# The second attention's query and key rows made from one dense projection per chunk and spread through DRAM; the first norm scaled by ScalarE

**Profile.** How to read it: one execution, slowest core, us unless ns; L and a number is a source line. 1 busy time by engine, 2 the same in 40 slices (tenths; PEclk the granted TensorE clock), 3 DMA queues, 4 the chain that set the end, 5 groups by cost and what they waited for, 6 DMA issues and landing times. The chain is left out here.

```text
span 617.3 us, 12093 instructions
## 1 busy us (share of the span) xinstructions
PE 547.7 (89%) x4033; PEld 412.8 (67%) x4033; DVE 459.6 (74%) x1084; ACT 345.1 (56%) x581; POOL 379.1 (61%) x362
## 2 busy tenths in 40 slices
PE   4578988868999999999769998998878999999996
PEld 3456665647888888887435565654557888888884
DVE  4878659867789798568557777788767688796664
ACT  3334464445555555655446777775656555555553
POOL 4676886535666766777837667754136566666664
PEclk9789999999999999999869999998989999999999
DMA  7020200042333424432000000000032344444341
GB/s 185 8 78 2 79 2 2 8 82 82 108 96 126 125 89 122 99 117 52 1 1 2 2 3 2 1 2 1 4 95 89 105 108 139 103 134 127 93 146 31
DMA packets 33864, 40.88 MB, mean 66 GB/s; under 512 B 4994, under 2 KB 17299, under 8 KB 33811
## 3 DMA queue, kind: packets, MB, share of 16 engines
q1 hardware_dynamic: 30704, 39.73, 22.8%
q10 hardware_dynamic: 3106, 0.48, 0.4%
HBM read 38.88 MB, written 1.31 MB: 65 GB/s over the span
## 5 line engine op out<-in xcount | busy, mean ns | idle before, releaser
L559 POOL TENSOR_TENSOR KS<-PT,QS 128x512 fp32r<-128x512 f32 x144 | 185.9, 1292 | 124.3 <-ACT QS L737 115.3
L732 ACT ACTIVATE bank<-bank 128x512 f32<-128x512 f32 x128 | 74.5, 582 | 109.5 <-PE bank L757 109.1
L1454 DVE TENSOR_TENSOR PT<-CS,bank 128x512 f32<-128x512 f32 x128 | 87.5, 683 | 51.1 <-PE bank L757 50.6
L755 PE MATMUL bank<-XH,WH 128*128 128x512 f32 (+1 forms) x288 | 115.4, 401 | 0.8 <-DVE PT L1332 0.8
L757 PE MATMUL bank<-XH,WL 128*128 128x512 f32 (+1 forms) x288 | 113.3, 393 | 0.0
L756 PE MATMUL bank<-XL,WH 128*128 128x512 f32 (+1 forms) x288 | 113.0, 393 | 0.0
L1352 DVE TENSOR_REDUCE MEXP<-bank 128x4 f32<-128x1024 f32 x64 | 78.2, 1222 | 31.9 <-PE bank L864 31.1
L1459 DVE TENSOR_TENSOR PT<-PT,bank 128x512 f32<-128x512 f32 x128 | 88.0, 687 | 10.2 <-ACT bank L732 2.4
L737 ACT ACTIVATE QS<-PT 128x512 fp32r<-128x512 f32 x144 | 90.0, 625 | 5.7 <-DVE PT L1459 5.3
L660 ACT ACTIVATE PT<-bank 128x1024 f32<-128x1024 f32 x64 | 65.4, 1022 | 35.3 <-PE bank L898 35.0
L921 PE MATMUL bank<-PT,V 128*32 128x256 f32 (+1 forms) x1024 | 65.6, 376 | 2.1 <-POOL PT L505 1.3
(11 more groups left out here) (175 smaller groups left out, 937.8 us busy)
## 6 DMA issues: line engine op xcount, KB each, us to landing
CS<-combine_rows SPq DMA_DIRECT2D x128, 256.0 KB, 3.2
out_dram<-X SPq DMA_DIRECT2D x4, 256.0 KB, 3.7
stage<-in_L_ffn_gate_w_dram SPq DMA_DIRECT2D x5, 192.0 KB, 2.6
stage<-in_L_ffn_up_w_dram SPq DMA_DIRECT2D x5, 192.0 KB, 3.0
stage<-in_L_ffn_down_w_dram SPq DMA_DIRECT2D x5, 192.0 KB, 3.8
X<-in_L_attn_a_x_dram SPq DMA_DIRECT2D x1, 768.0 KB, 7.5
X<-in_L_attn_a_x_dram SPq DMA_DIRECT2D x1, 256.0 KB, 3.0
combine_rows<-CB SPq DMA_DIRECT2D x8, 32.0 KB, 2.2
```

The source lines that it names most:

```text
L559: pool.tensor_tensor(GL[:, (u - 1) % 3, :], GG[:, (u - 1) % 3, :], GH[:, (u - 1) % 3, :].bitcast(f32), ALU.subtract).then_inc(F.gl, 1)
L732: act.activation(TH[:, u, :] if u < SHARED else G[u % 3][:, :], G[u % 3][:, :], ACT.Silu).then_inc(F.th, 1)
L755: pe.matmul(out, wh, vh, start=start, stop=False)
L1454: dve.tensor_tensor(ab, CS[:, e % CBUFS, :], U[u % 3][:, :], ALU.mult).then_inc(F.b, 1)
```

**Starting point.**

- time, median of 3 runs: 620.72 us (618.37 to 622.65)
- the profiled execution: 619.04 us, span 617.3 us
- TensorE (PE) busy: 547.7 us, 89% of the span
- VectorE (DVE) busy: 459.6 us, 74%
- ScalarE (ACT) busy: 345.1 us, 56%
- GpSimd (POOL) busy: 379.1 us, 61%
- VectorE, four norm operations `XN<-X` at 19.51: 4.51 us
- VectorE maxima, queries with maxima (second attention): 1.22 us, 0.41 us each
- ScalarE exponential, biased rows (second attention): 1.02 us, 0.69 us each
- ScalarE table load at 122.78, first expert layer: 1.28 us
- TensorE's granted clock from 300 to 320 us, and from 340 to 360 us: 0.70, 1.00

**Reference program.**

```
x = x + linear_attention(layernorm(x))   # 16 heads of 8; phi = elu + 1, causal; Wq, Wk, Wv, Wo, bo
x = x + experts(layernorm(x))            # 16 experts, top 4 of 2 of 4 groups, and 2 shared
x = x + softmax_attention(layernorm(x))  # 16 heads of 8; qkv = x @ Wqkv.T + bqkv
x = x + experts(layernorm(x))            # the same weights as above

# softmax_attention
scores = q @ k.T / sqrt(8)
out = (softmax(scores) @ v) @ Wo.T + bo
```

**Change tried.** In the second attention each chunk has one projection for q and one for k, both of 128 dense rows (16 heads of 8). They run in slots 2 and 4 of the chunk before, behind the value product, and the projection for the values in slot 5. ScalarE writes the biased result twice: as high half (HP) and in full (PHI). GpSimd subtracts to give the low half. The sync engine's queue writes these rows to a DRAM tensor, head by head in the order high, low, copy and a constant part, and reads them back as QS and KS for each head group. The slots start at 2 in place of 0, as slots 0 and 1 held only projections. The late units move with them. The first norm of chunks 1 to 3 is applied by ScalarE with a scale and a shift, the shift from GpSimd. GpSimd's zeroing of the second V buffer is spread over four slots, weight pieces are split two slots later, and two small activations ask for ScalarE's tables ahead of their use. The setup of weights and bias columns handles one copy of each head in place of three. CB's loads use one set of semaphores for both expert layers.

```diff
-        PIECE_SLOTS = [5, 7, 13, 15, 21, 23]
+        PIECE_SLOTS = [7, 9, 15, 17, 23, 25]
-        NORM0_APPLY = {3: 1, 6: 2, 10: 3}
+        NORM0_SCALE = {3: 1, 6: 2, 10: 3}
-        FIRST_SLOT = [0, 0]
+        FIRST_SLOT = [0, 2]
+        PROJECTION_SLOT = {2: 0, 4: 1}
-        LATE_UNITS = {0: (0, 1), 2: (2,), 3: (3, 4, 5), 4: (6, 7, 8, 9, 10), 5: (11, 12, 13, 14), 6: (15, 16), 7: (17,)}
+        LATE_UNITS = {2: (0, 1), 3: (2,), 4: (3, 4, 5), 5: (6, 7, 8, 9), 6: (10, 11, 12), 7: (13, 14), 8: (15, 16), 9: (17,)}
...
         # sync
+            def spread_rows(c):
+
+                A, r = AT[1], c % 2
+                for w in range(2):
+                    sp.wait_ge(A.px, 2 * c + w + 1)
+                    for part in (0, 1 + w):
+                        sp.dma_start(spread[w, r, :, part, :, :], HP[:, w, :].bitcast(f32)).then_inc(A.qw, 16)
+                    sp.wait_ge(A.lo, 2 * c + w + 1)
+                    sp.dma_start(spread[w, r, :, 2 - w, :, :], PHI[:, w, :]).then_inc(A.qw, 16)
+                sp.wait_ge(A.qw, 16 * (4 + 6 * (c + 1)))
+                for j in range(HG):
+                    if c:
+                        sp.wait_ge(A.s2[LAST_PAIR], 2 * (SLOTS * (c - 1) + 2 * j + 2))
+                    elif j:
+                        sp.wait_ge(FF[0].d, UNITS * CHUNKS - 3 + j)
+                    for w, t in enumerate((QS, KS)):
+                        sp.dma_start(t[:, j, :].bitcast(f32),
+                                     spread[w, r, HG * j:HG * (j + 1)].rearrange("h s c t -> (h s c) t"))\
+                          .then_inc(A.qr[j], 16)
...
         # gpsimd
+            def first_shift(c):
+                pool.wait_ge(LN[0].rs, c + 1)
+                pool.tensor_tensor(RM[:, :], MV0[:, c * CT:(c + 1) * CT, 0], RS0[:, c * CT:(c + 1) * CT],
+                                   ALU.mult).then_inc(LN[0].nb, 1)
+                pool.wait_ge(LN[0].nb, 2 * c - 1)
+                pool.wait_ge(LN[0].xn, c)
+                pool.tensor_tensor(NB[:, :], RM[:, :], NEG[:, :], ALU.mult).then_inc(LN[0].nb, 1)
...
-            def rows_high(p):
-                b = p % BPC
-                pool.wait_ge(AT[1].px, p + 1)
-                pool.tensor_tensor(HP[:, p % 2, :], PHI[:, p % 2, :], HEADS[:, 2 - b:3 - b].broadcast_to([P, CHUNK]),
-                                   ALU.mult).then_inc(AT[1].hp, 1)
...
+            def rows_low(c, w):
+                pool.wait_ge(AT[1].px, 2 * c + w + 1)
+                pool.tensor_tensor(PHI[:, w, :].bitcast(f32r), PHI[:, w, :], HP[:, w, :].bitcast(f32),
+                                   ALU.subtract).then_inc(AT[1].lo, 1)
...
         # scalar
+            def first_scale(c):
+                act.wait_ge(LN[0].nb, 2 * c)
+                act.wait_ge(LN[0].xt, c)
+                for t in range(CT):
+                    j = c * CT + t
+                    i = act.activation(XN[:, t, :], X[:, j, :], ACT.Identity, bias=NB[:, t:t + 1], scale=RS0[:, j:j + 1])
+                i.then_inc(LN[0].xn, 1)
...
-                act.activation(PHI[:, p % 2, :], bank[:, :], ACT.Identity, bias=BIAS[:, 4 * b + j:4 * b + j + 1])\
-                   .then_inc(AT[1].px, 1)
+            def biased_rows(c, w, bank):
+
+                act.wait_ge(AT[1].pj, 2 * c + w + 1)
+                if c:
+                    act.wait_ge(AT[1].qw, 16 * (4 + 6 * c))
+                act.activation(HP[:, w, :], bank[:, :], ACT.Identity, bias=BIAS[:, w:w + 1])
+                act.activation(PHI[:, w, :], bank[:, :], ACT.Identity, bias=BIAS[:, w:w + 1]).then_inc(AT[1].px, 1)
...
+                    if n == 27:
+                        act.activation(scratch[:, :], NEG[:, 0:1], ACT.Silu)
...
+                    if n == 3:
+                        act.activation(scratch[:, :], NEG[:, 0:1], ACT.Exp)
                     probabilities(1, n - 4)
                     output()
-                    if n + 2 < ITEMS:
-                        biased_rows(n + 2, PJ)
+                    if g - 1 in PROJECTION_SLOT and c + 1 < CHUNKS:
+                        biased_rows(c + 1, PROJECTION_SLOT[g - 1], PJ)
                     probabilities(0, n - 3)
...
         # tensor
-                w = slice(P * j, P * (j + 1))
-                three(bank[:, :], QKH[:, b, w], QKL[:, b, w], ch(XH, cc, CHUNK), ch(XL, cc, CHUNK)).then_inc(AT[1].pj, 1)
+                three(bank[:, :], QKH[:, w, :], QKL[:, w, :], ch(XH, c, CHUNK), ch(XL, c, CHUNK)).then_inc(AT[1].pj, 1)
...
-                    if x == 0:
-                        pe.wait_ge(A.qs, i // 2 * 2 + 2)
+                    if x == 0 and b == 0:
+                        pe.wait_ge(A.qr[j], 32 * (cc + 1))
...
-                    if n + 2 < ITEMS:
-                        projection(n + 2, PJ)
                     scores(1, n - 2)
                     scores_less_maxima(0, n - 3)
                     values_product(n - 4)
-                    if g == 1 and 0 < c < CHUNKS:
-                        values(1, c, MT)
+                    if g in PROJECTION_SLOT and c + 1 < CHUNKS:
+                        projection(c + 1, PROJECTION_SLOT[g], PJ)
+                    if g == 5 and c + 1 < CHUNKS:
+                        pe.wait_ge(A.px, 2 * c + 4)
+                        values(1, c + 1, PJ)
...
         # vector
-                if n in NORM0_APPLY:
-                    first_apply(NORM0_APPLY[n])
```

More of the change, by code:

```diff
@@ L59, in __init__ @@
             self.px = sem(prefix + "px")
-            self.hp = sem(prefix + "hp")
-            self.qs = sem(prefix + "qs")
+            self.lo = sem(prefix + "lo")
+            self.qw = sem(prefix + "qw")
+            self.qr = [sem(f"{prefix}qr{j}") for j in range(4)]
             self.mt = sem(prefix + "mt")
@@ L70, with __init__ @@
 class ExpertSems:
-    def __init__(self, sem, prefix):
+    def __init__(self, sem, prefix, rows):
         self.g = sem(prefix + "g")
@@ L76, in __init__ @@
         self.cr = sem(prefix + "cr")
-        self.cl = [sem(f"{prefix}cl{i}") for i in range(CBUFS)]
+        self.cl = rows
         self.th = sem(prefix + "th")
@@ L164, in hybrid_block @@
         nat = stage[:, 0, :, :, :].rearrange("p a b c -> p (a b) c")
-        QKR = [OTT[:, :].rearrange("p (h c) -> p h c", c=32), XS[:, :].rearrange("p (h c) -> p h c", c=32)]
-        QKH = sb("QKH", [P, 2, H * 32], f32r)
-        QKL = sb("QKL", [P, 2, H * 32], f32r)
+        QKR = [OTT[:, 0:DM], XS[:, 0:DM]]
+        QKH = sb("QKH", [P, 2, DM], f32r)
+        QKL = sb("QKL", [P, 2, DM], f32r)
         WQH = sb("WQH", [P, 2, DM], f32r)
@@ L176, in hybrid_block @@
         BROW = OTS[0:1, 0:3 * DM]
-        SROW = CB[0:1, 0:2 * H * 32].rearrange("p (w x) -> p w x", w=2)
-        BIAS = sb("BIAS", [P, 2 * HG])
+        SROW = CB[0:1, 0:2 * DM].rearrange("p (w x) -> p w x", w=2)
+        BIAS = sb("BIAS", [P, 2])
+        EIGHTH = sb("EIGHTH", [P, 1])
         HEADS = sb("HEADS", [P, HG])
@@ L263, in hybrid_block @@
         s_out = sem("stored")
-        LN = [NormSems(sem, f"ln{k}_", k % 2) for k in range(4)]
+        LN = [NormSems(sem, f"ln{k}_", k != 2) for k in range(4)]
         AT = [AttentionSems(sem, f"at{k}_", k) for k in range(2)]
-        FF = [ExpertSems(sem, f"ff{k}_") for k in range(2)]
+        s_row_buffer = [sem(f"combine_row{i}_loaded") for i in range(CBUFS)]
+        FF = [ExpertSems(sem, f"ff{k}_", s_row_buffer) for k in range(2)]
         def ch(t, c, n):
@@ L378, in _ @@
                 piece(p)
+            sp.wait_ge(s_pc, 10)
+            for r in range(2):
+                for w, t in enumerate((QS, KS)):
+                    sp.dma_start(spread[w, r, :, 3, :, :], t[:, 0, :].bitcast(f32)).then_inc(AT[1].qw, 16)
+            def spread_rows(c):
[12 more added lines that the diff above has]
+                        sp.wait_ge(FF[0].d, UNITS * CHUNKS - 3 + j)
+                    for w, t in enumerate((QS, KS)):
+                        sp.dma_start(t[:, j, :].bitcast(f32),
+                                     spread[w, r, HG * j:HG * (j + 1)].rearrange("h s c t -> (h s c) t"))\
+                          .then_inc(A.qr[j], 16)
             def store(c):
@@ L400, in rows @@
                         store(c - 1)
-            for k in range(2):
-                for c in range(CHUNKS):
-                    rows(k, c)
+            for c in range(CHUNKS):
+                rows(0, c)
+            for c in range(CHUNKS):
+                spread_rows(c)
+            for c in range(CHUNKS):
+                rows(1, c)
             store(CHUNKS - 1)
@@ L416, in _ @@
             pool.memset(EPS[:, :], LN_EPS)
[L417 to L420, removed]
+            pool.memset(NEG[:, :], -1.0).then_inc(s_pc, 1)
             pool.memset(V[:, 0, :, :, :], 0.0)
@@ L447, in _, with late_zeros, late_ones, route_constants @@
             i.then_inc(s_pc, 1)
-            def late_constants():
-                pool.memset(V[:, 1, :, :, :], 0.0)
+            def late_zeros(t):
+                i = pool.memset(V[:, 1, t, :, :], 0.0)
+                if t == CT - 1:
```

(71 more changed lines are left out.)

61 lines of the change are left out of this document (23 added, 38 removed).

**Effect.** Faster: a run takes 4.0% less time than it did.

The changed kernel takes 595.58 us (median of 4 runs, 592.93 to 599.03). The ratio to the kernel before is 0.9598, with a 95% interval of 0.9534 to 0.9662: 4.0% faster, about 25 us. The range given, 602 to 619, does not hold it.

The account below looks back on a forecast made before the run. Two stretches were taken to carry the sum: the first attention's norm and the second attention from its turn on. 620.7 - 9 - 2 - 2 - 2.5 + 6.5 = 611.7, said as 611 us, range 602 to 619.

Parts of the forecast that it names:

- slightly: All kernel: relief of GpSimd shortens other VectorE work a little, taking the sum of 611.7 to 611 us.
- the mechanism: Both attentions: VectorE's small operations stretch beside GpSimd's long work, up to 4.73 us for four, and TensorE waits behind.
- the first norm, 9 us: First attention: norm on ScalarE removes TensorE waits of 3.47 and 4.24 us, plus about 1.5 us more; 9 us saved.
- the turn into the second attention: After the first expert layer: norm beside GpSimd takes 2.92 us, TensorE idles 4.12 us; 2 us come back.
- the 2 us for both loads: Table loads at 122.78 and 303.48 us, 1.28 us each, leave the path when asked for early; 2 us saved.
- The middle of the second attention: Second attention's slots: 0.1 us saved per slot, 2.5 us over some 25; six projection slots lose about 1 us each, 6 us.
- The rival: Second attention: idler TensorE's clock falls, 1 us more in each of 28 slots, turn waits for DRAM; 630 us, slower 0.06.
- the 0.5 us set aside for it: Second attention, first chunk: rows of the second group through DRAM may come late and cost 0.5 us.

**Why the prediction was right in its direction and 15 us short.**

**The step that failed, and the main cause: the place of the routing, which the sum put at nothing.** The change also starts the routing of the second chunk in unit 4 of each expert layer in place of unit 0. The forecast never spoke of that line of the diff, and for all VectorE work besides the norms it allowed under 1 us ("slightly"). With that line alone put back, the changed kernel took 609.1 us against 595.6 (four executions each, 606.6 to 612.3 and 592.9 to 599.0), 13.5 us more; made alone in the kernel before, it took 9.8 us off 621. The reason is in the rows. Early in the layer three routing operations of 16 or 32 elements, which take 0.17 to 0.19 us by themselves, stand next to GpSimd's low halves and last 1.17 to 1.30 us each. VectorE's last normalisation of the attention is queued behind them, and TensorE idles 3.61 us at the first layer and 3.39 us at the second; right behind both its granted clock was 0.50, which costs about 2 us more at each. Four units later nothing urgent is queued behind them, and neither the idle stretch nor the lower clock is there. It is as large as the whole miss of 15 us but for 2 to 5: 611 less 10 to 13.5 is 597.5 to 601.

**Right: the mechanism.** The forecast said that VectorE's operations stretch beside GpSimd's long ones and hold TensorE behind them. It priced this for the norms alone. The small routing operations in the last chunk of the second attention are the same case: a sum of 64 elements fell from 1.18 to 0.23 us when GpSimd's rows went, and three others by 0.7 to 1.0 us each.

**Wrong size: the first norm, 9 us.** The two idle stretches of 3.47 and 4.24 us did go, and at the eighth item the kernel was 9.3 us ahead, as forecast. At the end of the attention 2.3 us were left. With the norm alone put back on VectorE the kernel took 597.9 us, 2.4 us more, within the spread of single executions, and the attention ended 2.6 us later in its trace. The forecast took an early lead for a saving, without asking what the later slots would do with it. Two places give back 5.8 of the 7 us. In one a weight piece of 2.63 us on GpSimd stands before a product that TensorE waits 3.26 us for. In the other the routing's small operations, 0.18 us each before the change, meet GpSimd's work and last 0.77 and 0.95 us, TensorE waits 2.98 us and then runs at the lower clock. Splitting the pieces in their old slots again ended that attention only 0.9 us sooner, so their slots alone are not the reason; which other part of the change brought the operations together was not isolated.

**Wrong size: the turn into the second attention, about 4 us forecast for table load and norm together, 9.0 us found.** One table load, 1.28 us, did leave the path here. The other stood ahead of the first expert layer, and there nothing was gained: the kernel was 2.3 us ahead at the attention's last head and 1.7 us at the layer's first Silu. So of the 2 us for both loads about 1.3 came. The norm fell from 2.92 to 1.11 us, with TensorE's wait behind it from 4.12 to 0.60. What the forecast left out is that the two projections and rows of the first slots no longer precede the first scores, which came 3.7 us after the last Silu and not 6.5. By place, 4.6 us are gained up to the first exponential and 4.4 us behind it; how they divide by cause was not settled, as the granted clock moves in the same stretch.

**The middle of the second attention: 3.5 us net loss forecast, 4.3 us lost, for another reason.** The forecast charged 1 us to each of the six slots with a projection and credited 0.1 us to each slot without. At full clock the two cancel: the eight slots of the third chunk took 33.7 us before and 33.5 us after, the slots with a projection 4.52 and 4.57 us, 0.6 and not 1 us above the 3.9 of a quiet one. The credit was right in quiet slots, where a projection given back cost 0.05 us or nothing, and too small in the busier slots of the last chunk, where it cost 0.35 us (1.4 us in four slots). Of the loss about 3 us came from two slots in which TensorE's clock fell to 1.2 GHz, 1.5 us each.

**The rival did not come.** It said that TensorE, idler now, would have its clock taken down in the second attention, at 1 us in each of 28 slots, for 630 us; on top of 611 that price would give 639. Over the whole second attention the granted clock was 0.94 before the change and 0.95 after. That a lower clock can cost several us there is shown: with the weight pieces alone back in their old slots, an edit of the first attention, the trace had 0.59, 0.59 and 0.80 of full clock over 60 us of the second, in place of 0.83, 0.91 and 0.91, and lost 6 us. But executions of one and the same kernel differ as much (mean clock 0.954 to 0.980, 599.0 to 592.9 us), so no edit is shown to be the cause. Thirteen projections given back to TensorE did not prevent it either (601.5 us, clock 0.74 over 20 us of the last chunk), so idleness from missing projections is not shown as its cause. The path through DRAM cost 0.27 us of one wait, less than the 0.5 us set aside for it.

**Open.** The routing's place accounts for 10 to 13.5 of 25 us, the norm on ScalarE for some 2.4, if for anything beyond the spread. The other 9 to 13 us lie mostly in the second attention, where the two traces show 9.0 + 5.6 - 4.3 = 10.3 us, with the clock's share in it. The fall of GpSimd's work there could not be priced: put back as idle work it cost 6.7 us (602.3 us), but that run lost most of it at the low clock, which also came without it. In the last chunk four slots at full clock took 19.4 us before and 16.0 after, and 17.4 with the projections put back: 1.4 us are theirs, and the other 2.0 are of the size of the stretched routing operations, which was not tested apart from the clock.

**What to carry to other kernels.**

Read every line of a diff for what it moves on VectorE's queue, a table of slots too: a 0.17 us operation beside a GpSimd operation can take 1.3 us, and it is dear exactly where something urgent is queued behind it. Put such work where nothing waits behind it. A lead at one point of a trace is a saving only if it is still there at the end, so lay both traces side by side at several places.

**What the runs showed of the hardware.**

- Some VectorE operations on SBUF show the wait for a GpSimd operation in their own duration, with no idle time before them: 1.28 us for `PMX<-SBI`, 1.18 for `SBI<-SC,RB`, 2.92 against 1.11 for four operations of the norm. In the kernel before, `PMN<-SBI` took 0.18 us six times and 1.30 us the two times that it began within a long GpSimd operation. Others are not touched: the norm's statistics (`LNST<-X`) take 0.28 us beside GpSimd's work as elsewhere, and the maxima, which read a bank, 1.22 us. The page "GPSIMD Engine Reference" of the Trainium skill, section "Specifications", names VectorE instructions with two SBUF inputs or in a two-port mode as those that contend; the rows agree for `PMX<-SBI` and `SBI<-SC,RB`, which have two SBUF inputs.
- TensorE's clock fell to 0.50 right behind idle stretches of 3.3 to 3.6 us at all four starts of an expert layer with the early routing (two in the kernel before, two with the routing put back), and stayed at 1.00 at those starts in the changed kernel and in the kernel before with the late routing, where no such stretch stood.
- The same code runs at another clock from one execution to the next: four executions of the changed kernel had a mean granted clock of 0.954 to 0.980, and took 599.0 to 592.9 us. The page "TensorE: Matmul & The Clock Gate" of the Trainium skill, Part 1, says that the gate knows only two levels and that where work falls in its free-running window decides when it opens. The traces agree on the two levels (0.50 and 1.00); that the window makes the difference between executions no run here shows. In this kernel it makes differences of some 5 us in a single trace, so one trace does not price a change of 1%.
